# Decoder layer on eight cores: rotation out of PSUM, bias and sink by TensorE, two-term maximum, absolute values unscaled, input first, output projection in four parts

### What is the reference?

```python
# x: (32, 100, 256) f32, ctx: (32, 1444, 64); a core takes 4 of the 32 sequences
def attn(x):                      # 32 query heads, 8 key/value heads, head size 64
    qkv = x @ qkv_w.T + qkv_b
    q, k, v = split(qkv)
    q, k = rope(q), rope(k)       # [x1*cos - x2*sin, x2*cos + x1*sin]
    logits = einsum('bqhmd,bkhd->bhmqk', q, k) / 8, causal mask
    m = max(logits, -1)
    e = exp(logits - m)
    w = e / (sum(e, -1) + exp(sinks - m))
    return einsum('bhmqk,bkhd->bqhmd', w, v) @ out_w.T + out_b
def xattn(x, ctx):                # 16 heads of 16, causal, no sink, no bias
    return softmax(mask((x @ Wq.T) @ (ctx @ Wk.T).T / 4)) @ (ctx @ Wv.T) @ Wout.T
def ffn(x):                       # rows of x and of the weights are rounded to fp8
    r = max(abs(row)); q = fp8(row * 448 / r)
    g, u = qlinear(w_gate), qlinear(w_up)
    t = silu(g) * u
    return qlinear(quantise(t), w_down)
x = x + attn(layernorm(x))
x = x + xattn(layernorm(x), ctx)
x = x + ffn(layernorm(x))
```

### What does the change do?

The query and key bias is laid out as rows in three bf16 terms by a transpose and five small VectorE operations at the start, and a matmul of 84 rows adds it to each half of a `qk` tile; VectorE then reads the tile in PSUM for both multiplications, and frees it with the second, so that ScalarE has no part in it. The sink becomes a 101st key: rows in three bf16 terms beside the mask, a value row of zeros with a one in the column of ones, so that the sum of the values' matmul holds it. The negated maximum is kept in two bf16 terms instead of three. The absolute values of the rounding are taken with a fixed scale, as soon as their input is there, and the row's scale is applied by the next VectorE operation. The input is loaded first, the constants in three lots, the masks in four. The self attention's output projection is four units of 12 matmuls, which wait for their own part of the transposed outputs.

```diff
 # order of the work
-    (0, ('wload', 1)), (0, ('load',)), (0, ('zero',)), (0, ('ln', 1)), ...
+    (0, ('load',)), (0, ('consts', 0)), (0, ('wload', 0)), (0, ('wload', 1)), (0, ('consts', 1)), (0, ('zero',)),
+    (0, ('bias',)), (0, ('ln', 1)), (0, ('wsplit', 1)), (0, ('nrm', 1)), (1, ('load',)), (0, ('wload', 11)),
+    (0, ('consts', 2)), (0, ('indices',)), ...
...
-    (0, ('wsplit', 22)), (1, ('kload',)), (0, ('Y', 'a', 0, 0)), (0, ('OT', 'a', 1, 0)), (1, ('qload', 2)),
+    (0, ('Y', 'a', 0, 1)), (0, ('Y', 'a', 0, 2)), (0, ('Y', 'a', 0, 3)), (0, ('OT', 'a', 1, 0)), (1, ('qload', 2)),
 # SyncE: the maximum's rows beside the mask, two terms in place of three
-                    wait_at(sp, mr_rdy[kind], g, G, b + 1)
+                    wait(sp, drained(at, *unit))
                     stand(sp)
-                    for k in range(3):
-                        sp.dma_start(MB[kind][b][T + k:T + k + 1, 0:h * T], MR[kind][b][0:h, k, :]).then_inc(mb_ld[kind][b], 16)
+                    for k in range(2):
+                        sp.dma_start(MB[kind][b][MAXR + k:MAXR + k + 1, 0:h * T], MR[kind][b][0:h, k, :]).then_inc(mb_ld[kind][b], 16)
 # TensorE
-            pe.wait_ge(const_ld, 16 * len(consts))
+            pe.wait_ge(id_ld, 2 * 16)
...
+                rows, keys = (SINKR + 3, TK) if kind == "a" else (SINKR, T)
                 for k in range(2):
                     h0 = 8 * j + 4 * k
+                    pe.matmul(tile(at, *t)[0:keys, k, 0:4 * T], idb[0:rows, 0:keys], MB[kind][b][0:rows, h0 * T:(h0 + 4) * T],
+                              start=True, stop=False)
                     out = tile(at, *t)[0:T, k, 0:4 * T]
-                    pe.matmul(out, idb[:], MB[kind][b][:, h0 * T:(h0 + 4) * T], start=True, stop=False)
...
-            def project(at, kind, b):
+            def project(at, kind, b, j):
                 t = ("Y", kind, b, 0)
-                n, w = (16, wo) if kind == "a" else (CD, wxo)
+                n, w = (4, wo) if kind == "a" else (CD, wxo)
...
-                wait(pe, claim(at, *t), *(drained(at, "OT", kind, b, j) for j in range(4 if kind == "a" else 1)))
-                for c in range(n):
+                if j == 0:
+                    wait(pe, claim(at, *t))
+                wait(pe, drained(at, "OT", kind, b, j))
+                last = kind == "c" or j == 3
+                for c in range(n * j, n * j + n):
...
                     for h in range(2):
-                        u, col = QUAD_ORDER[unit[1]], h * P
+                        u, col, out = QUAD_ORDER[unit[1]], h * P, ps[:, 0, h * N:(h + 1) * N]
+                        pe.matmul(out, bT[:], pick[:, 2 * u + h:2 * u + h + 1].broadcast_to([BR, N]), start=True, stop=False)
                         for c in range(CD):
-                            ins = product(ps[:, 0, h * N:(h + 1) * N], lambda k: wqk[k][:, u, c, col:col + P],
-                                          lambda k: xT[1][k][:, c, :], HL, c == 0, c == CD - 1)
+                            ins = product(out, lambda k: wqk[k][:, u, c, col:col + P], lambda k: xT[1][k][:, c, :],
+                                          HL, False, c == CD - 1)
 # ScalarE
-                elif what == "qk":
-                    ...
-                    for h in range(2):
-                        ins = act.activation(ab[:, n % 2, h, :], tile(at, *unit)[:, 0, h * N:(h + 1) * N], ACT.Identity,
-                                             bias=bqk[:, 2 * u + h:2 * u + h + 1])
-                    ins.then_inc(free_sem(at, *unit), 1)
...
-                elif what == "mT" and unit[1] == "a":
-                    ...
-                    act.activation(es[b][:], sm[b][:], ACT.Exp).then_inc(es_rdy, 1)
...
-                    wait_at(act, yk_rdy, g, G, b + 1)
+                    wait_at(act, xn3_rdy, g, G, b + 1)
...
-                    act.activation(yM, XN[3][:, b, :], ACT.Abs, scale=kMy[:, b:b + 1]).then_inc(abs_rdy, 1)
+                    act.activation(yM, XN[3][:, b, :], ACT.Abs, scale=2.0 ** 20).then_inc(abs_rdy, 1)
...
-                    wait_at(act, tk_rdy, g, G, b + 1)
-                    act.activation(tM, us, ACT.Abs, scale=kMt[:, b:b + 1]).then_inc(abs_rdy, 1)
+                    wait_at(act, t_rdy, g, G, b + 1)
+                    act.activation(tM, us, ACT.Abs, scale=2.0 ** 20).then_inc(abs_rdy, 1)
 # VectorE: rounding (the weight rows in the same way), bias rows (sink rows in the same way), rotation
+                settled(g)
                 dve.wait_ge(abs_rdy, job)
-                step(dve.tensor_scalar(m, m, SUB, None, ALU.max))
+                step(dve.tensor_scalar(m, m, k, SUB, ALU.mult, ALU.max))
...
+                elif what == "bias":
+                    wait(dve, filled(at, *unit))
+                    step(dve.tensor_copy(bT[:], ps[0:BR, 0, 0:P]))
+                    settled(g)
+                    step(dve.tensor_tensor(SUM[0:BR, 0:P], ps[0:BR, 0, 0:P], bT[:], ALU.subtract))
+                    settled(g)
+                    step(dve.tensor_copy(bT[32:32 + QP, :], SUM[32:32 + QP, 0:P]))
+                    step(dve.tensor_copy(bT[64:64 + QP, :], SUM[64:64 + QP, 0:P]))
+                    settled(g)
+                    dve.tensor_tensor(bT[64:64 + QP, :], SUM[64:64 + QP, 0:P], bT[64:64 + QP, :],
+                                      ALU.subtract).then_inc(free_sem(at, *unit), 1)
...
-                    wait(dve, drained(at, *unit))
-                    dve.tensor_tensor(abcos[:, k], ab[:, k], cosT[:].unsqueeze(1).broadcast_to([P, 2, N]), ALU.mult)
-                    dve.tensor_tensor(ab[:, k], ab[:, k], sinT[:].unsqueeze(1).broadcast_to([P, 2, N]), ALU.mult).then_inc(rope_rot, 1)
+                    wait(dve, filled(at, *unit))
...
+                    wait_at(dve, rope_sum, g, QUADS, n - 1)
+                    x = ps[:, 0, 0:2 * N].rearrange("p (k n) -> p k n", k=2)
+                    dve.tensor_tensor(abcos[:, k], x, cosT[:].unsqueeze(1).broadcast_to([P, 2, N]), ALU.mult).then_inc(rope_rot, 1)
+                    dve.tensor_tensor(ab[:, k], x, sinT[:].unsqueeze(1).broadcast_to([P, 2, N]),
+                                      ALU.mult).then_inc(free_sem(at, *unit), 1)
...
-                    dve.scalar_tensor_tensor(out=rest, in0=ps[0:nh, 0, 0:T], scalar=-1.0, in1=m[0:nh, 0, :],
+                    dve.scalar_tensor_tensor(out=m[0:nh, 1, :], in0=ps[0:nh, 0, 0:T], scalar=-1.0, in1=m[0:nh, 0, :],
                                              op0=ALU.mult, op1=ALU.subtract).then_inc(free_sem(at, *unit), 1)
-                    wait(dve, drained(at, *unit))
-                    step(dve.tensor_copy(m[0:nh, 1, :], rest))
-                    settled(g)
-                    dve.tensor_tensor(m[0:nh, 2, :], rest, m[0:nh, 1, :], ALU.subtract).then_inc(mr_rdy[kind], 1)
-                    ...
-                        dve.scalar_tensor_tensor(out=sm[b][:], in0=mx["a"][b][:], scalar=-scale, in1=sink_bc[:],
-                                                 op0=ALU.mult, op1=ALU.add).then_inc(sm_rdy, 1)
...
-                    if kind == "a":
-                        wait_at(dve, es_rdy, g, G, b + 1)
-                        step(dve.tensor_tensor(den[:, j % 2].rearrange("p (k h) -> p k h", k=2), v[:, :, :, hd],
-                                                   es[b][:, 8 * j:8 * j + 8].rearrange("p (k h) -> p k h", k=2), ALU.add))
-                        settled(g)
-                        step(dve.reciprocal(rden[kind][:, j % 2], den[:, j % 2]))
-                    else:
-                        step(dve.reciprocal(r, v[:, :, :, hd]))
+                    step(dve.reciprocal(r, v[:, :, :, hd]))
```

More of the change, by code:

```diff
@@ L41 @@
 STAGES = 12
+QP = 2 * QUADS
+BR = 64 + QP
+TK = T + 1
+MAXR, SINKR = T, T + 2
 ZEROED = 3 + 1 + 3 * G
@@ L62 @@
 ORDER = (
[L63 to L72, removed]
@@ new lines @@
+    (0, ('wload', 2)), (0, ('onehot',)), (0, ('wload', 3)), (0, ('wload', 10)), (0, ('qk', 0)), (0, ('wload', 4)),
+    (0, ('wsplit', 3)), (0, ('qk', 1)), (0, ('later', 0)), (0, ('later', 1)), (0, ('later', 2)), (0, ('later', 3)),
+    (0, ('sink',)), (0, ('wsplit', 10)), (0, ('split', 0)), (0, ('wsplit', 2)), (0, ('count', 'd')),
+    (0, ('wload', 6)), (1, ('nrm', 1)), (0, ('count', 'u')), (0, ('wload', 16)), (0, ('wload', 8)),
+    (0, ('wsplit', 11)), (0, ('qk', 2)), (0, ('split', 1)), (0, ('qk', 3)), (0, ('wload', 7)), (0, ('wload', 9)),
@@ new lines @@
+    (0, ('wsplit', 4)), (0, ('wsplit', 5)), (0, ('wsplit', 6)), (0, ('v', 0)), (0, ('split', 2)), (0, ('qk', 4)),
+    (0, ('split', 3)), (0, ('kload',)), (0, ('wsplit', 7)), (0, ('qk', 5)), (0, ('wsplit', 9)), (0, ('split', 4)),
+    (0, ('qk', 6)), (0, ('v', 1)), (0, ('split', 5)), (0, ('wsplit', 8)), (0, ('qk', 7)), (0, ('wsplit', 16)),
+    (0, ('mask rows', 0)), (0, ('qload', 0)), (0, ('split', 6)), (0, ('split', 7)), (0, ('qk', 8)), (0, ('qk', 9)),
+    (1, ('xT', 1)), (0, ('scale rows', 0)), (0, ('M', 'a', 1, 0)), (0, ('qload', 1)), (0, ('cload',)),
@@ new lines @@
```

(130 more changed lines are left out.)

103 lines of the change are left out of this document (48 added, 55 removed), and 76 rows, old and new, of the table ORDER.

### Where does the old version spend its time?

How to read it: one execution, slowest core, us unless ns; L and a number is a source line. 1 busy time by engine, 2 the same in 40 slices (tenths; PEclk the granted TensorE clock), 3 DMA queues, 4 the chain that set the end, 5 groups by cost and what they waited for, 6 DMA issues and landing times.

```text
span 255.7 us, 4749 instructions; the slowest of 8 cores (245.8 to 255.7 us)
## 1 busy us (share of the span) xinstructions
PE 188.4 (74%) x1692; PEld 160.5 (63%) x1692; DVE 196.1 (77%) x437; ACT 107.4 (42%) x239; POOL 118.5 (46%) x124
## 2 busy tenths in 40 slices
PE   0056859368629997997998799999999897670803
PEld 0053637356528897897896589899987786650501
DVE  0396899798698798997799678754589788989581
ACT  3014555444234586736652355452342143432211
POOL 3147556984994676985943042705113332503000
PEclk9999576968795999799799999999999999997555
DMA  5975556473861137754401020200010000000000
GB/s 102 267 227 213 157 158 177 111 166 96 170 202 55 68 97 187 193 140 96 132 20 40 6 58 3 60 4 3 11 21 3 3 3 4 17 0 16 0 16 16
DMA packets 24416, 21.20 MB, mean 83 GB/s; under 512 B 16370, under 2 KB 20314, under 8 KB 24394
## 3 DMA queue, kind: packets, MB, share of 16 engines
q1 hardware_dynamic: 23850, 19.47, 28.6%
q0 software_dynamic: 544, 1.44, 2.6%
HBM read 15.88 MB, written 4.51 MB: 80 GB/s over the span
## 4 chain that ended last, share of the span: by engine, by line
DVE 42%; PE 34%; issue 12%; ACT 4%; POOL 4%; DMA 1%; SPq 0%; DVEq 0%; ACTq 0%; POOLq 0%
PE slot L591 9%; PE slot L520 6%; DVE rope L1219 4%; DVE row_max_a L1234 4%; DVE rope L1218 3%; PE slot L564 3%; PE slot L572 2%; DVE row_max_c L1234 2%; PE slot L567 2%; PE slot L568 2%; DVE ffn_rows L1088 2%; POOL rope_sums L1009 2%; PE slot L744 2%; DVE wqk_lo L1128 2%; DVE ffn_rows L1142 1%
## 5 line engine op out<-in xcount | busy, mean ns | idle before, releaser
L520 PE MATMUL slot<-xT_hi,wqk_hi 128*128 128x200 f16 x80 | 25.2, 315 | 14.7 <-DVE wqk_lo L1128 7.7
L979 POOL TENSOR_TENSOR ffn_rows<-ffn_rows 128x512 f32<-128x512 f32 (+2 forms) x8 | 11.6, 1447 | 40.7 <-DVE ffn_rows L1088 40.7
L1009 POOL TENSOR_TENSOR rope_sums<-rope 128x200 f32<-128x200 f32 x20 | 20.7, 1037 | 15.5 <-DVE rope L1219 15.0
L591 PE MATMUL slot<-V,probs 100*100 100x68 f32 x256 | 25.8, 256 | 0.0
L520 PE MATMUL slot<-xT_hi,wqk_lo 128*128 128x200 f16 x80 | 25.5, 319 | 0.0
L520 PE MATMUL slot<-xT_lo,wqk_hi 128*128 128x200 f16 x80 | 25.5, 318 | 0.0
L591 PEld LDWEIGHTS slot<-V,probs 100*100 100x100 f32 x256 | 24.8, 172 | 0.9 <-issue 0.3
L520 PEld LDWEIGHTS slot<-xT_hi,wqk_hi 128*128 128x128 f16 x80 | 9.9, 124 | 17.4 <-issue 12.1
L544 PE MATMUL slot<-maskM,idb 100*100 100x400 bf16 x48 | 18.1, 378 | 2.4 <-issue 1.9
L864 ACT ACTIVATE rope<-slot,bqk 128x200 f32<-128x200 f32 x40 | 14.6, 420 | 11.0 <-PE slot L520 10.4
L996 POOL TENSOR_TENSOR rstd<-var_eps,half 100x1 f32<-100x1 f32 (+1 forms) x10 | 6.4, 636 | 26.2 <-DVE var_eps L1167 26.2
(11 more groups left out here) (206 smaller groups left out, 598.2 us busy)
## 6 DMA issues: line engine op xcount, KB each, us to landing
rotated_qk<-split SPq DMA_DIRECT2D x20, 200.0 KB
QA<-rotated_qk SPq DMA_DIRECT2D x32, 100.0 KB, 3.1
XK<-in_woT SPq DMA_DIRECT2D x8, 256.0 KB, 3.3
QA<-in_wqkT SPq DMA_DIRECT2D x6, 256.0 KB, 7.3
maskT_m<-in_maskT SPq DMA_DIRECT2D x2, 625.0 KB
XK<-in_wqkT SPq DMA_DIRECT2D x4, 256.0 KB, 5.0
KA<-rotated_qk SPq DMA_DIRECT2D x8, 100.0 KB, 2.8
ffn_rows<-in_w_down SPq DMA_DIRECT2D x2, 352.0 KB, 3.1
```

The lines of the kernel that those rows point to most:

```text
L520: ins = pe.matmul(out, a(x), b(y), start=(first and i == 0), stop=(last and i == len(pairs) - 1))
L591: ins = pe.matmul(tile(at, *t)[0:T, n // 4, (n % 4) * W:(n % 4) * W + W], PR[kind][:, p, n * T:(n + 1) * T], v, start=True, stop=True)
L979: pool.tensor_tensor(w, w, wf[2][0:rows, 0:m * cols], ALU.subtract).then_inc(row_sub, 1)
L1009: pool.tensor_tensor(rsum[:, k, 0, :], abcos[:, k, 0, :], ab[:, k, 1, :], ALU.subtract)
```

### What were the times without the change?

| | before |
|---|---|
| time, median of 3 executions | 250.72 us (249.85 to 250.91) |
| profiled execution: span of its slowest core (core 0) | 255.7 us |
| spans of the eight cores in it | 245.8 to 255.7 us |
| busy, share of the span | PE 74%, DVE 77%, ACT 42%, POOL 46% |

### What was predicted before the run?

VectorE was taken to pace 20 to 140 us, TensorE 140 to 200 us, and a dependent chain through VectorE the end. Terms: 2.5 + 5 - 1.5 + 1 + 1 = 8 us gained, so 242.7 us, range 236 to 250 us.

### Faster or slower?

Run time went down by 3.8%.

| | before | after |
|---|---|---|
| time, median of 4 executions | 250.81 us | 240.85 us |
| ratio, with its 95% interval | | 0.9624 (0.9587 to 0.9661) |
| profiled execution: slowest core, median of the cores | 255.7, 246.8 us | 239.2, 238.5 us |
| busy share of the slowest core: PE, DVE, ACT, POOL | 74%, 77%, 42%, 46% | 76%, 79%, 38%, 46% |

The changed kernel is faster by 3.8%, or (1 - 0.9624) x 250.8 = 9.4 us. One of its four executions, at 259.93 us, was disturbed (one die at a lower clock) and stays out of the ratio.

A forecast was written before the change was run, and what follows sets the result against it.

The forecast's parts named there:

- the start: Before the first statistics: input loaded first arrives by 5 to 6 us, bias rows give back 1.5 us; 2.5 us gained.
- the bias matmuls: On TensorE in the projections: 40 matmuls of 200 columns, 3.4 us, partly in idle time; 1.5 us lost.
- VectorE's relief: Rotation 8.3 us and softmax bookkeeping about 6 us taken off VectorE; 5 of these 14 us counted as gained.
- The rotation: Its two VectorE multiplications, 892 and 654 ns, take 566 ns each from PSUM; 20 tiles save VectorE 8.3 us.
- The absolute value at the end: On the final dependent chain: the 0.89 us absolute value moves beside the maximum; 1 us gained.
- The projection in parts: Self attention's output projection, split into parts: perhaps 1 us gained.
- The rival: Narrow slots held by busy VectorE stall TensorE 0.4 us per tile, 20 tiles; 253 us; slower by over 0.5%: 0.10.

### Why was the prediction right, and where its steps missed?

The kernel takes 240.85 us instead of 250.81 us, a ratio of 0.9624 (0.9587 to 0.9661), which is 9.4 us. Foretold were 242.7 us and 8 us gained. The direction and the size held. The terms held less well. The gains at the start and at the end were taken 1.0 and 0.8 us too large, the cost of the bias matmuls 0.7 to 1.2 us too large, and the gain from VectorE's relief 3.7 us too small. These errors cancel in part, so the nearness of the sum is in part luck.

**The main cause** is work and waits taken from VectorE, in two nearly equal halves, each shown by putting it back alone. With the rotation as before (ScalarE copies the tile to SBUF with the bias, VectorE multiplies there) the kernel took 245.07 us, a ratio to the kernel before of 0.9813: 4.7 us. With the sink's exponential and the third term of the maximum as before it took 244.99 us, a ratio of 0.9782: 4.0 us. The two need not add up exactly, but their sum, 8.7 us, is most of the 9.4 us; by the mean span of the eight cores they are 3.5 and 3.9 of 9.3 us. By the traces (medians of eight cores) the changed kernel is 0.9 us ahead of the kernel before at the first rotation, 8.0 us at the last one, and 8.3 us at the end. The rotation put back loses 3.8 us up to the last rotation and the softmax part only 0.9 us. Behind it the first loss shrinks to 2.1 us at the last values output, and the second grows to 2.7 us.

**The rotation.** The prediction held that both multiplications, 892 and 654 ns in the mean on the profiled core, would take 566 ns each out of PSUM. They take 561 and 565 ns. But the profiled core was the slowest, 7 us above the others: by the same formula the saving of VectorE's time is 8.3 us there and 3.5 to 5.5 us on the seven other cores. A kernel that read ScalarE's copy in SBUF took 245.72 us, and one with the same copy made, but VectorE reading PSUM, 242.62 us: the place it reads is worth 3.1 us (2.6 us by the ratios), and the hop through ScalarE another 1.9 us by the ratio. The long operations go with GpSimd. Of the 57 multiplications over 0.6 us on the eight cores before, 46 began while a GpSimd instruction ran, and each of these ended about 0.43 us after it; one took 1.64 us, while the median is 563 ns in either place. After the change 136 of 320 began beside a running GpSimd instruction, and none took over 576 ns. No run takes GpSimd's work away, so this link rests on the traces. The Trainium skill states such a link ("SBUF — State Buffer", section "Who interferes with whom"): a VectorE instruction with two inputs in SBUF contends with a GpSimd instruction that reads SBUF, and one with at most one SBUF input, outside the perf modes that use two ports, does not. By that rule, the trace agrees, with at most 576 ns for the one and up to 1,639 ns for the other on core 5.

**How much of VectorE's relief reaches the end** was the term that was mis-sized. 14 us of VectorE's time were foretold, of which 5 would be gained, because GpSimd, the loads and the layout's round trip stand beside VectorE. Both numbers were off, in opposite ways. With the rotation's saving of the seven other cores and the 5.4 us measured for the softmax part (193.6 us busy instead of 188.2 us on core 5), the 14 us are 9 to 11 us, and the two halves put back cost 4.7 and 4.0 us. The same error was made once more before the softmax part was put back: 1 to 2 us were expected, because much of it lies where TensorE is full, and 4.0 us were measured. Its third term lengthens the way from a row maximum to the second scores, 2.99 us against 1.95 us from the first operation to the last issue of a DMA, but that is not shown to be what costs: with the third term alone put back, no stage of the trace was later than in the changed kernel. With the sink's additions put back too, the last values output came 3.2 us later than with the third term alone.

**The bias matmuls** were priced at 1.5 us. With and without them, on the kernel that copies to SBUF, the ratios are 0.9801 and 0.9813, and the mean spans of the cores 241.9 and 241.1 us: 0.3 to 0.8 us. That they fall mostly into TensorE's idle time would explain it and is not shown.

**The start** was to give 2.5 us. The first statistics came 1.2 us earlier and the first rotation 0.9 us. With the order of the loads put back the kernel took 242.11 us, a ratio of 0.9684: 1.5 us, just clear of noise. The input did come earlier, but the work on identity and bias then started at 4.4 to 6.7 us on the eight cores, instead of 4.3 to 4.6 us with the old order, and the bias rows keep VectorE for 3.3 us from there, until 9.9 us on core 5. So the statistics waited for them in place of the input. The prediction took 1.5 us off for these rows; they take 3.3 us, and what they start from is itself loaded later.

**The absolute value at the end** was to give 1 us and gave about 0.2: on core 5 the stretch from the last row maximum to the last subtraction took 4.80 us before and 4.62 us after. ScalarE's 0.89 us did leave the chain, but they had hidden VectorE's output of the other sequence, some 0.8 us, which now stands on it.

**The projection in parts** was to give 1 us and was not measured alone. On core 5 TensorE waited 0.7 us for the last parts of the transposed outputs before, and that wait is gone from its list after.

**The rival**, tiles kept longer by VectorE while TensorE stalls with two slots, exists: on core 5 TensorE waited 1.9 us for ScalarE's copies before, and 7.0 us for the second multiplication after. But the waits for weight splits (8.4 to 4.2 us) and for the values' bias (3.6 us to none), which the same VectorE had kept late, fell at the same time. In sum they are 11.2 us instead of 13.9.

Two things stay open. One is how the softmax half divides between the sink (1.1 us by the ratio of the times, 2.4 us by the mean of the cores) and the third term (2.9 or 1.5 us, and nothing in its trace). The other is the clock: from 20 to 80 us TensorE was granted 0.80 of full speed before and 0.89 after (medians of the cores), 0.83 with the rotation put back and 0.88 with the softmax part put back. Full speed is 2.4 GHz, and such a mean mixes it with the lower level of 1.2 GHz. How much of the gain goes through this clock was not separated.

### What carries over to other kernels?

Where VectorE and GpSimd both work on tiles in SBUF, look at the longest operations of a group and not at its median: a product that reads PSUM instead ran at 561 to 565 ns where the one out of SBUF reached 1,639 ns, and ScalarE's copy was saved too. Read such a saving off more than one core: the slowest one showed 8.3 us, the others 3.5 to 5.5 us. Where an engine is busy for 82 to 87% of a stretch, as VectorE was here, expect more than a third of the time taken from it to reach the end: 5.4 us of its busy time were worth 4.0 us. Before counting a wait as gained, look for what ran in its shadow and what lands in its place: here the input came earlier and the bias rows later, and an absolute value left the chain and an output took its place.

### What did the runs show of the hardware?

A VectorE product with both inputs in SBUF that began while a GpSimd instruction ran, and took over 0.6 us, ended 428 to 436 ns after that instruction in all 46 cases. GpSimd's additions also had very long instances beside VectorE's products in SBUF, up to 3,645 ns against a median of 618 ns on core 5. Once the products read PSUM, the longest was 1,061 ns on core 5 and 2,168 ns on the worst core. This had not been counted, and GpSimd's first sum of a tile ran at a mean of 1,040 ns before and 692 ns after on core 5. A bias matmul of 84 rows whose moving operand is one column repeated 200 times took 285 ns in the profile's groups, where the f16 matmuls of 200 columns beside it took 280 to 282 ns; these overlap, and at full clock they started 80 to 90 ns apart. The slowest core sets the time and does not follow the mean of the cores closely: with the third term put back the time rose by 2.9 us by the ratio and the mean span by 1.5 us.
